# One-hot matrices of the early sums: ScalarE's Square and Relu in place of VectorE's compare

### What is the reference?

```python
Wxh = x @ Wl.T + bl
h = jax.nn.silu(rbf @ Wf1.T + bf1)
f_ij = h @ Wf2.T + bf2
msg = f_ij * Wxh[j]
agg = jax.ops.segment_sum(msg, i, num_segments=x.shape[0])
```

### Which lines change?

ScalarE negates a unit's keys, writes `(iota - key)^2` for each tile with the negated key as the bias of a Square, and turns all tiles into one-hots by one `Relu(1 - that)` in place. Each unit's one-hots lie tile after tile instead of interleaved, so TensorE reads each matrix as 128 adjacent columns. VectorE's compare goes. ScalarE takes over its wait for a free one-hot buffer and signals the one-hot itself.

```diff
@@ -900,6 +900,7 @@
             assert at + EARLY_MOST * P // 2 <= early_keys_at
             assert places_end - EARLY_MOST * P // 2 >= S * T * RW // 2 + 2 * BATCH * T * D + S * PARTS * D // 2
             early_sum = ps_agg[1][:, 0:D]
+            minus_key = work[:, work_at + T * P + T * D:work_at + T * P + T * D + EARLY_MOST]
 
             stretches = [(0, FILL_PASSES, None, False), (FILL_PASSES, KEPT_UNTIL, None, False),
                          (KEPT_UNTIL, early_starts[0] - BEHIND, None, False)]
@@ -1045,10 +1046,19 @@
                     def early_copies(n):
                         rows = early_rows[n.slot][:, 0:n.tiles * RW // 2]
                         to = bass.ds(n.at, n.tiles)
+                        row_keys = rows.bitcast(BF16).rearrange("p (t w) -> p t w", w=RW)[:, :, 3 * D:3 * D + 2]
                         e.wait_ge(e_ld[n.slot], (n.number // S) * 16 + 16)
-                        e.copy(early_keys[:, :, to],
-                               rows.bitcast(BF16).rearrange("p (t w) -> p t w", w=RW)[:, :, 3 * D:3 * D + 2].rearrange("p t k -> p k t"))
-                        e.copy(early_ew[:, to], rows.rearrange("p (t w) -> p t w", w=RW // 2)[:, :, RW // 2 - 1]).then_inc(e_kc, 1)
+                        e.activation(minus_key[:, 0:n.tiles], row_keys[:, :, 0], ACT.Copy, scale=-1.0).then_inc(e_kc, 1)
+                        e.copy(early_keys[:, :, to], row_keys.rearrange("p t k -> p k t"))
+                        e.copy(early_ew[:, to], rows.rearrange("p (t w) -> p t w", w=RW // 2)[:, :, RW // 2 - 1])
+                        place = early_places[n.slot % 2]
+                        e.wait_ge(e_mm, n.number + S - 1)
+                        e.wait_ge(e_kc, n.number * 2 + 1)
+                        for t in range(n.tiles):
+                            last = e.activation(place[:, t * P:(t + 1) * P], iota[:, 1:P + 1], ACT.Square, bias=minus_key[:, t:t + 1])
+                        last.then_inc(e_kc, 1)
+                        e.wait_ge(e_kc, n.number * 2 + 2)
+                        e.activation(place[:, 0:n.tiles * P], place[:, 0:n.tiles * P], ACT.Relu, scale=-1.0, bias=1.0).then_inc(e_oh, 1)
 
                     e.wait_ge(started, 1)
                     hidden(0, 0)
@@ -1132,10 +1142,10 @@
                         e.wait_ge(e_oh, n.number + 1)
                         e.wait_ge(m, count_of(i, j))
                         rows = early_rows[n.slot].bitcast(BF16).rearrange("p (t w) -> p t w", w=RW)
-                        place = early_places[n.slot % 2][:, 0:P * n.tiles].rearrange("p (n t) -> p n t", t=n.tiles)
+                        place = early_places[n.slot % 2]
                         for t in range(n.tiles):
                             for c in range(PARTS):
-                                last = e.matmul(early_sum, place[:, :, t], rows[:, t, c * D:(c + 1) * D],
+                                last = e.matmul(early_sum, place[:, t * P:(t + 1) * P], rows[:, t, c * D:(c + 1) * D],
                                                 start=(t == 0 and c == 0), stop=(t == n.tiles - 1 and c == PARTS - 1))
                         last.then_inc(e_mm, 1)
 
@@ -1237,13 +1247,6 @@
                         e.tensor_tensor(rows_b[j][:, :, 2 * D:3 * D], left, rows_b[j][:, :, D:2 * D],
                                         ALU.subtract).then_inc(lw, 1)
 
-                    def early_onehot(n):
-                        e.wait_ge(e_kc, n.number + 1)
-                        e.wait_ge(e_mm, n.number + S - 1)
-                        place = early_places[n.slot % 2][:, 0:P * n.tiles].rearrange("p (n t) -> p n t", t=n.tiles)
-                        e.tensor_tensor(place, early_keys[:, 0:1, bass.ds(n.at, n.tiles)].broadcast_to([P, P, n.tiles]),
-                                        iota_rep[:, :, 0:n.tiles], ALU.is_equal).then_inc(e_oh, 1)
-
                     def early_total(n):
                         e.wait_ge(e_mm, n.number + S + 1)
                         if isinstance(n.number, int) and n.number == 0:
@@ -1252,7 +1255,7 @@
                         e.tensor_tensor(agg[:, at, :].rearrange("p b d -> p (b d)"), early_sum,
                                         xs[:, at, :].rearrange("p b d -> p (b d)"), ALU.add)
 
-                    def steady(i, j, now=None, before=None):
+                    def steady(i, j, before=None):
                         if before and before.exists:
                             early_total(before)
                         products(i, j)
@@ -1262,8 +1265,6 @@
                         after(earlier, i, j)
                         low_part(i, j)
                         after(positions, i, j)
-                        if now and now.exists:
-                            early_onehot(now)
 
                     step = stepper(e, f_end)
                     step(e.memset(reached, 0.0))
@@ -1288,7 +1289,7 @@
 
                     def pass_(i, k, opening):
                         for j in range(S):
-                            steady(i, j, unit(i, j, k, opening), unit(i, j, k, opening, 2))
+                            steady(i, j, unit(i, j, k, opening, 2))
 
                     block_onehot(0, 0)
                     node_window(0, 0)
@@ -1297,7 +1298,7 @@
                     over_passes(e, pass_, rows_checked)
                     K = len(EARLY) - 1
                     for j in range(S - 1):
-                        steady(passes - 1, j, unit(passes - 1, j, K, False), unit(passes - 1, j, K, False, 2))
+                        steady(passes - 1, j, unit(passes - 1, j, K, False, 2))
                     early_total(unit(passes - 1, S - 1, K, False, 2))
                     products(passes - 1, S - 1)
                     rest_part(passes - 1, S - 1)
```

### Where does the old version spend its time?

How to read it: one execution, slowest core, us unless ns; L and a number is a source line. 1 busy time by engine, 2 the same in 40 slices (tenths; PEclk the granted TensorE clock), 3 DMA queues, 4 the chain that set the end, 5 groups by cost and what they waited for, 6 DMA issues and landing times. The chain is left out here.

```text
span 3307.2 us, 57203 instructions
## 1 busy us (share of the span) xinstructions
PE 2055.3 (62%) x18002; PEld 1373.5 (42%) x18002; DVE 2563.2 (78%) x4987; ACT 1002.6 (30%) x2288; POOL 2348.0 (71%) x2177
## 2 busy tenths in 40 slices
PE   2655555555565556667666666664784666658876
PEld 2222222222222223333343344443773555547776
DVE  6777777777777777777877787774875999978887
ACT  3222222222222222222222222221676666640001
POOL 0677777777777777777777777774334888868776
PEclk8888888888878888888888888886755766769999
DMA  7644445333333334444444455434654999989997
GB/s 199 189 131 124 124 124 150 94 95 95 94 94 95 95 116 128 125 135 137 138 137 142 144 150 147 141 109 131 195 169 143 349 364 363 356 322 397 397 395 299
DMA packets 261217, 605.85 MB, mean 183 GB/s; under 512 B 112847, under 2 KB 130127, under 8 KB 248375
## 3 DMA queue, kind: packets, MB, share of 16 engines
q1 hardware_dynamic: 186330, 385.45, 38.1%
q0 software_dynamic: 67488, 210.15, 17.2%
q10 hardware_dynamic: 7205, 7.74, 0.9%
HBM read 403.92 MB, written 199.25 MB: 182 GB/s over the span
## 5 line engine op out<-in xcount | busy, mean ns | idle before, releaser
L1332 POOL DMA_INDIRECT region_rows<-x_space,pos x1664 | 1662.9, 999 | 533.5 <-issue 504.2
L1128 PE MATMUL ps_cnt<-ident,work 128*128 128x128 f32 x832 | 172.4, 344 | 762.5 <-DVE work L1228 762.5
L1035 ACT CAST x_space<-ps_cnt 128x512 bf16<-128x512 f32 x208 | 121.9, 586 | 1468.7 <-PE ps_cnt L1128 1468.7
L1128 PEld LDWEIGHTS ps_cnt<-ident,work 128*128 128x128 f32 x832 | 112.9, 172 | 932.2 <-issue 932.2
L1217 DVE TENSOR_REDUCE rank<-work 128x8 f32<-128x784 f32 x208 | 323.5, 1555 | 21.8 <-DVE work L1213 0.5
L1121 PE MATMUL ps_fx<-work,w_wf 128*128 128x512 f32 x416 | 252.5, 690 | 68.9 <-ACT work L1026 67.7
L1233 DVE TENSOR_TENSOR work<-ps_cnt,x_space 128x512 f32<-128x512 f32 x208 | 143.9, 692 | 117.9 <-ACT x_space L1035 117.9
L1114 PE MATMUL ps_fx<-work,x_space 128*64 128x512 bf16 x1248 | 230.8, 488 | 0.0
L1091 PE MATMUL ps_th<-x_space,w_wf 128*128 128x512 f32 x416 | 218.5, 608 | 12.1 <-DMA x_space<-rbf 12.1
L1197 DVE COPY x_space<-edges_space 128x16 f32 (+1 forms) x208 | 41.6, 200 | 221.8 <-DMA region_rows<-x_space,pos 221.4
L1213 DVE TENSOR_TENSOR work<-onehot,ps_rank 128x784 f32<-128x784 bf16 x208 | 202.0, 971 | 7.2
(11 more groups left out here) (276 smaller groups left out, 5341.1 us busy)
## 6 DMA issues: line engine op xcount, KB each, us to landing
tmp_space<-key_rows SPq DMA_DIRECT2D x98, 576.0 KB, 8.0
x_space<-rbf SPq DMA_DIRECT2D x104, 512.0 KB, 3.8
tmp_space<-rel_rows SPq DMA_DIRECT2D x104, 512.0 KB
region_rows<-x_space,pos POOLq DMA_INDIRECT x1664
tmp_space<-region_rows SPq DMA_DIRECT2D x48, 441.0 KB, 4.1
tmp_space<-region_rows SPq DMA_DIRECT2D x25, 588.0 KB, 4.8
region_rows<-x_space SPq DMA_DIRECT2D x12, 1176.0 KB, 7.4
tmp_space<-region_rows SPq DMA_DIRECT2D x25, 539.0 KB, 4.4
```

The costliest lines, as they stand in the source:

```text
L1128: last = e.transpose(ps_cnt[:, t * P:(t + 1) * P], product[:, t * P:(t + 1) * P], ident[:, :])
L1332: e.indirect_dma_start(out=region_rows, out_offset=bass.IndirectOffsetOnAxis(ap=pos[j][:, t:t + 1], axis=0), in_=rows_f[j][:, t, :], in_of ...
```

### How long did it take before?

| | |
|---|---|
| median of 3 executions | 3297.32 us (3295.63 to 3303.48) |
| profiled execution: its time / its span | 3309.26 us / 3307.2 us |
| VectorE busy, whole span | 2563.2 us (78%) |
| GpSimd busy, whole span | 2348.0 us (71%) |
| TensorE busy, whole span | 2055.3 us (62%) |
| ScalarE busy, whole span | 1002.6 us (30%) |
| granted TensorE clock, whole span | 0.8 of full speed |
| first to last early copies of ScalarE (98 units) | 1197.1 to 2224.6 us |

### Faster or slower?

The changed kernel takes 3292.02 us (median of 22 executions, 3280.88 to 3299.74), the kernel before 3301.35 us in the same series (22 executions, 3294.59 to 3306.88). The medians are 9.3 us apart. The profiled execution after took 3285.66 us, its span is 3283.6 us.

A forecast was written before the change was run, and what follows sets the result against it. The prediction took GpSimd's scatters to set the pace where the change acts. Its only gain was shorter scatters, 17 us and also a ceiling, for a forecast of 3281 us, range 3271 to 3294.

The forecast's parts named there:

- GpSimd paces, and VectorE's own time is worth little: From 1200 to 2225 us GpSimd's scatters and 0.30 us gaps fill the window; VectorE's 0.96 us compare is not fully on the path.
- The compare costs by lengthening scatters: Beside the early sums, the compare's cost is longer scatters: 1010 ns on average, against 988 ns before those sums begin.
- overlap: First way the compare could lengthen GpSimd's scatters beside the early sums: by running at the same time; no separate size.
- VectorE's last part coming late inside a scatter's record: Second way scatters could lengthen: VectorE's last part comes late, and that wait counts inside a scatter's record; no separate size.
- The size, 780 scatters x 22 ns = 17 us: Removing the compare brings scatters beside the early sums back to 988 ns, saving 17 us, also called a ceiling.
- ScalarE has room: In a 12-tile group, ScalarE's Squares and Relu take about 6.4 us with waits, ending at 2112.9, before TensorE's sums at 2113.48.
- Adjacent weights are worth nothing here: Adjacent one-hot columns may shorten TensorE's weight loads, which is worth nothing while GpSimd paces.
- Two table loads in each group, the way to slower: Silu and Square need different tables on ScalarE: two 1283 ns loads per group, some 85 us, about 3380 us; slower 0.09.

### Why the direction was right and the size was not

The main cause of the outcome, 8.2 us less: GpSimd issues the scatters back to back and sets the pace of this part, and a scatter that begins while VectorE runs an instruction with two inputs in SBUF is held until that instruction ends. VectorE's compare was such an instruction. In the trace of the kernel before, 44 of the 55 scatters that began inside a compare were held, 11.8 us in all, and the other eleven began in its first 0.03 or last 0.15 us; the change took these holds away. With a useless two-input fp32 instruction of the compare's length put back into the changed kernel, the whole gain was lost (ratio to the kernel before 1.0011, interval 0.9999 to 1.0022). With a one-input fp32 reduction of the same length put there instead, it stayed (0.9968, interval 0.9955 to 0.9982).

Point by point:

- **GpSimd paces, and VectorE's own time is worth little: right.** From 1200 to 2225 us GpSimd was busy or in its 0.30 us gaps throughout, before and after. VectorE's waits for scattered rows in that window rose from 49.2 to 132.9 us when the compare went, and an equally long reduction could be added at no cost.
- **The compare costs by lengthening scatters: right, with two ways left open.** The forecast named overlap, or VectorE's last part coming late inside a scatter's record. The runs show the first: long scatters end 0.84 us after the end of the VectorE instruction inside which they began. VectorE's last part of the message split (L1237 before, L1247 after) holds scatters in the same way, being itself an instruction with two inputs in SBUF, and not by being late. In the traces before and after the held ones are mostly the third and fourth of a group's eight, not the first, which is the one that waits for that part.
- **The size, 780 scatters x 22 ns = 17 us: the step that failed.** It took all of the difference between the stretch before the early sums (988 ns a scatter) and the stretch beside them (1010 ns) for the compare's. The compare's own holds in the trace of the kernel before are 11.8 us, 15 of the 22 ns. The other 7 ns are a net: beside the early sums L1237 holds for 11 ns a scatter more than ahead of them (12.8 us over the last 800 scatters, 3.2 us over 689), and other instructions for 4 ns less. With the compare gone the scatter came back to 993 ns only. The last 800 scatters took 1049.9 us before and 1036.4 after, 13.5 us less, and the holds add up to that: the compare's 11.4 us are gone, L1237's fell by 2.8 us to 9.9, and those of the other instructions rose by 0.7. The executions show 8.2 us, half of the 16.3 us that were forecast against 3297.32 us. That 3292.02 us still lies in the forecast range, 3271 to 3294, is owed to the width of the range. The holds that stayed are not ScalarE's doing: in the kernel that built almost no one-hots L1237 still held scatters for 7.5 us, with a ratio of 0.9975 to the kernel before.
- **ScalarE has room: right.** The estimate was at most 6.4 us for a 12-tile unit; Squares and Relu took 5.1 us, and ScalarE still waited 1.74 us for TensorE. Leaving nearly all of this work out changed nothing (0.9975 with it and without it).
- **Adjacent weights are worth nothing here: right.** TensorE's 36 loads went from 2.48 to 1.80 us. With the compare kept and only the reading made adjacent the ratio was 1.0016 (1.0001 to 1.0031), and with ScalarE's one-hots read interleaved 0.9964 (0.9952 to 0.9976).
- **Two table loads in each group, the way to slower: did not happen.** Both traces have seven table loads, none of them beside the Squares.

What stays open is why the executions gained less. The holds account for 13.5 us in the traces, and the executions show 8.2. The two profiled executions are 23.6 us apart, and the one before is slower than all 22 that were timed beside the change, so a single profile of each does not settle it. The four kernels that keep a two-input instruction at that place (the one before among them) took 1047.9 to 1052.5 us for the last 800 scatters and had ratios of 1 to 1.0016; the four without it took 1034.0 to 1036.4 us and 0.9964 to 0.9975. The means differ by 15.2 us in the stretch and by 0.36% in the ratio, which is 12 us. Behind the start of the last scatter the eight profiles take 1033.5 to 1041.1 us, on average 1037.8 with such an instruction and 1038.3 without: nothing is given back there that one profile of each could show. Whether the adjacent reading costs a few us was not settled either; both pairs lean that way, by 0.11% and 0.16%, with intervals that overlap or all but touch.

### What carries over to other kernels?

When GpSimd's indirect DMAs pace a stage, price a VectorE instruction by what it reads before its duration: here one with two inputs in SBUF was paid for in scatters held, a reduction or one that reads an operand from PSUM was not. Look in the timeline for scatters that end a fixed time after an instruction of another engine; that sum (11.8 us here), not the difference of two stretches' means (17 us), is the better estimate of what removing the instruction can bring (8.2 us, between 5.6 and 11.2). Moving the compare to ScalarE paid although VectorE had time to spare.

### What did the runs show of the hardware?

In the traces before and after, from 1200 to 2225 us, 297 and 269 scatters began well inside (0.045 us or more after the start, 0.16 us or more before the end) a VectorE instruction with one input in PSUM (L1213, L1228, L1233 of before; 158 and 146 of them) or one of the longer reductions (L1208, L1217). None of them was held. Those that hold are the two-input instructions on SBUF, bf16 or not, and one bf16 instruction with a single tensor input and one value per partition, L1188 (1024 elements in 0.48 us), with 12 scatters before; why that one holds no run here shows. All scatters longer than 1.0 us among the last 800, before and after, began inside one of these. The held scatter ends 0.83 to 0.85 us after the holder whatever its type. The Trainium skill, in "SBUF — State Buffer", section "Who interferes with whom", says that a VectorE instruction with two SBUF inputs contends with a GpSimd instruction that reads SBUF; the trace agrees, with 35 of 47 scatters held behind the two-input fp32 instruction and 0 of 41 behind the one-input reduction. That section also reports a probe in which two-input instructions left GpSimd's DMAs alone; for these indirect scatters the measurement is otherwise, 11 to 15 us of holds in four kernels, and it decides.
